# The second group norm of a four-layer convolution kernel: average ahead of the spectrum step, centring and fold inside steps, three steps at the boundary

**Trace summary.** How to read it: one execution, slowest core, us unless ns; L and a number is a source line. 1 busy time by engine, 2 the same in 40 slices (tenths; PEclk the granted TensorE clock), 3 DMA queues, 4 the chain that set the end, 5 groups by cost and what they waited for, 6 DMA issues and landing times.

```text
span 8434.2 us, 242282 instructions
## 1 busy us (share of the span) xinstructions
PE 7943.7 (94%) x93440; PEld 4687.9 (56%) x93440; DVE 5438.9 (64%) x9877; ACT 4106.7 (49%) x8130; POOL 1994.3 (24%) x2282
## 2 busy tenths in 40 slices
PE   3999999999999999999999999999999999999996
PEld 1455555555555555555555555555555555555565
DVE  3666776666766667766666766666666667666653
ACT  1445554445544455544455544455444555444552
POOL 1122212222212222212222212222122222122221
PEclk9999999999999999999999999999999999999998
DMA  4455656555556556566556565556565555665534
GB/s 100 94 117 109 131 115 128 118 115 115 124 120 130 112 111 124 118 128 126 115 110 125 116 128 122 114 113 127 116 130 112 116 122 115 127 126 114 108 69 99
DMA packets 2001422, 983.32 MB, mean 117 GB/s; under 512 B 1966037, under 2 KB 1966790, under 8 KB 2000198
## 3 DMA queue, kind: packets, MB, share of 16 engines
q1 hardware_dynamic: 1729350, 847.22, 48.7%
q10 hardware_dynamic: 270848, 119.57, 6.9%
HBM read 544.12 MB, written 528.73 MB: 127 GB/s over the span
## 4 chain that ended last, share of the span: by engine, by line
PE 78%; DVE 9%; DMA 7%; issue 3%; ACT 2%; SPq 2%; DVEq 0%; ACTq 0%; POOL 0%; POOLq 0%
PE PS L497 33%; PE PS L643 19%; PE PS L638 11%; PE PS L543 10%; DMA rows<-stage 5%; PE PS L582 5%; DVE ST L1006 1%; DVE A L1050 1%; DMA planes<-rows 1%; DVE stage L1050 1%; DVE z L1127 1%; SPq L389 1%; ACT stage L782 1%; DVE z L1141 1%; DVE ystage L1146 1%
## 5 line engine op out<-in xcount | busy, mean ns | idle before, releaser
L643 PE MATMUL PS<-Hb,P2w 64*64 64x448 f16 x25920 | 1890.1, 342 | 6.2 <-PE PS L643 1.6
L638 PE MATMUL PS<-Y,P3w 64*64 64x448 f16 x25920 | 1819.2, 343 | 28.7 <-DMA Y<-rowsy 16.2
L543 PE MATMUL PS<-A,PKw 128*128 128x448 f16 x8640 | 1662.4, 349 | 68.8 <-DVE A L1050 56.4
L497 PE MATMUL PS<-A,P1w 128*128 128x448 f16 x8064 | 1623.3, 354 | 17.5 <-DVE P1w L1079 17.5
L643 PEld LDWEIGHTS PS<-Hb,P2w 64*64 64x64 f16 x25920 | 1120.6, 105 | 595.1 <-issue 35.9
L782 ACT ACTIVATE last_tmp<-PS,PR 128x448 f32<-128x448 f32 (+1 forms) x480 | 295.1, 615 | 2217.4 <-PE PS L638 2217.4
L543 PEld LDWEIGHTS PS<-A,PKw 128*128 128x128 f16 x8640 | 811.6, 98 | 833.6 <-issue 54.1
L638 PEld LDWEIGHTS PS<-Y,P3w 64*64 64x64 f16 x25920 | 1041.1, 105 | 414.6 <-issue 129.2
L1114 DVE SCALAR_TENSOR_TENSOR X<-PS,PC,X 128x448 f32<-128x448 f32 (+1 forms) x480 | 316.6, 660 | 1415.9 <-PE PS L643 1415.9
L497 PEld LDWEIGHTS PS<-A,P1w 128*128 128x128 f16 x8064 | 753.1, 96 | 830.0 <-issue 67.6
L1006 DVE BATCH_NORM_STATS2 ST<-X 128x6 f32<-128x448 f32 (+1 forms) x1792 | 1044.6, 609 | 17.3 <-ACT X L782 17.3
(11 more groups left out here) (91 smaller groups left out, 8987.6 us busy)
## 6 DMA issues: line engine op xcount, KB each, us to landing
shifted<-stage SPq DMA_DIRECT2D x448, 232.0 KB, 4.6
moved<-shifted SPq DMA_DIRECT2D x2048, 50.8 KB, 2.2
A<-moved SPq DMA_DIRECT2D x448, 232.0 KB, 7.0
planes<-rows SPq DMA_DIRECT2D x512, 203.0 KB, 3.8
rowsy<-ystage SPq DMA_DIRECT2D x512, 199.5 KB, 3.4
X<-x SPq DMA_DIRECT2D x448, 224.0 KB, 4.2
Y<-rowsy ACTq DMA_DIRECT2D x352, 256.5 KB, 4.5
rows<-stage SPq DMA_DIRECT2D x384, 232.0 KB, 4.4
```

The lines of the kernel that those rows point to most:

```text
L497: mm = nc.tensor.matmul(dst, lhs, rhs, start=opens and t == 0, stop=t == len(terms) - 1)
L543: mm = nc.tensor.matmul(bank(PS[k % CB], n * W), lhs, rhs, start=t == 0, stop=t == len(terms) - 1)
L638: mm = nc.tensor.matmul(acc, lhs, rhs, start=opens[0] and t == 0, stop=closes[0] and t == n1 - 1)
L643: mm = nc.tensor.matmul(acc, lhs, rhs, start=opens[1] and t == n1, stop=closes[1] and t == n1 + n2 - 1)
```

**Starting point.**

- median of three runs: 8435.94 us (8429.1 to 8436.81)
- profiled execution: 8436.05 us, span 8434.2 us
- PE busy: 7943.7 us (94%)
- DVE busy: 5438.9 us (64%)
- ACT busy: 4106.7 us (49%)
- POOL busy: 1994.3 us (24%)
- chain that ended last: PE 78%, DVE 9%, DMA 7%, issue 3%, ACT 2%

**Reference program.**

```python
x = x + _L0_conv_ref(_gn(x), weight, bias, offsets)   # shift each channel, then 1x1 (einsum over channels)
x = x + _L1_conv_ref(_gn(x), K)                       # one 3x3 kernel, every channel alone
x = x + _L2_conv_ref(_gn(x), w1, ..., w2, ...)        # x + bn(conv3x3(prelu(bn(conv3x3(x))))) + haar edge(x)
x = x + _L3_conv_ref(_gn(x), weight, bias)            # rfft2, high-pass mask, 3x3 kernel in the spectrum, irfft2

def _gn(v, G=32, eps=1e-5):
    B_, C_, H_, W_ = v.shape
    g = v.reshape(B_, G, C_ // G, H_, W_)
    m = jnp.mean(g, axis=(2, 3, 4), keepdims=True)
    s = jnp.var(g, axis=(2, 3, 4), keepdims=True)
    return ((g - m) / jnp.sqrt(s + eps)).reshape(v.shape)
```

**Modification.** On TensorE the first average of the second group norm comes ahead of step 7 (it stood behind it), and the second average behind step 7. VectorE centres in the middle of step 6, after its z2, and takes the variance and the first two splits behind step 7; its fold is placed in the middle of step 8. ScalarE makes the splits 0 and 1 behind step 7 and folds behind step 8. The boundary has three steps, 7 to 9, and steps 10 to 18 run with conv1 chunks 0 to 8. The eight edge calls run with conv1 chunks 6 to 13 on TensorE; ScalarE's and GpSimd's last one comes behind the chunks.

```diff
--- before.py
+++ after.py
@@ -61,7 +61,7 @@
 W2SCALE = 64.0
 FFT_AT = 8
 FFT_L1 = K1 - FFT_AT
-FFT_GAP = 4
+FFT_GAP = 3
 FFT_C1 = STEPS - FFT_L1 - FFT_GAP
 PAIRS = K1 + 2
 L0_AT = 2
@@ -69,7 +69,7 @@
 GN0_AT = 7
 GATHERS = 6
 GN1_AT = 9
-EDGE_AT = 5
+EDGE_AT = 6
 SETUP_V = 21
 MSCALE = 8.0
 
@@ -275,7 +275,7 @@
 
         def edges_with(k):
 
-            return (k - EDGE_AT - 1,) if k >= EDGE_AT + 1 else ()
+            return (k - EDGE_AT - 1,) if EDGE_AT < k <= EDGE_AT + UNITS else ()
 
         def y_rows(u, par):
 
@@ -725,19 +725,17 @@
                         average(0, n, 1)
                     if back and k >= FFT_AT:
                         spectrum_step(b, k - FFT_AT)
-                if back:
-                    spectrum_step(b, FFT_L1)
                 if front:
                     eng.wait_ge(gv[0], due(n, 6, 6))
                 elif back:
                     eng.wait_ge(gv[3], due(b, 6, 6))
                 average(2, i, 0)
                 if back:
-                    spectrum_step(b, FFT_L1 + 1)
+                    spectrum_step(b, FFT_L1)
                 average(2, i, 1)
                 if back:
+                    spectrum_step(b, FFT_L1 + 1)
                     spectrum_step(b, FFT_L1 + 2)
-                    spectrum_step(b, FFT_L1 + 3)
                 for k in range(K0):
                     conv1(i, k)
                     if back and k < FFT_C1:
@@ -928,16 +926,13 @@
                 if back:
                     spectrum_step(b, FFT_L1)
                 split2(i, buf, 0)
+                split2(i, buf, 1)
                 if back:
                     spectrum_step(b, FFT_L1 + 1)
-                split2(i, buf, 1)
-                split2(i, buf, 2)
+                fold(2, i, P1w[:, 0, :], M1[:, :])
                 if back:
                     spectrum_step(b, FFT_L1 + 2)
-                fold(2, i, P1w[:, 0, :], M1[:, :])
-                if back:
-                    spectrum_step(b, FFT_L1 + 3)
-                for k in range(3, 7):
+                for k in range(2, 7):
                     split2(i, buf, k)
                 for k in range(K0):
                     if k >= 1:
@@ -957,6 +952,7 @@
                         load_y(b, 0)
                         load_y(b, 1)
                 conv1_hi(i, K0 - 1)
+                edges(i, buf, EDGES - 1, not back)
                 for q in range(PAIRS):
                     if back and q >= 2:
                         conv3(b, q - 2)
@@ -1114,7 +1110,7 @@
                 v.scalar_tensor_tensor(rows, bank(C2B[k % 3], n * W), PC[:, S2:S2 + 1], rows, op0=ALU.mult, op1=ALU.add)\
                     .then_inc(c2_ev, 1)
 
-            def spectrum_step(b, s):
+            def spectrum_step(b, s, middle=None):
                 inv = 1.0 / MSCALE
                 g = s - 1
                 if 0 <= g < FFTS:
@@ -1135,6 +1131,8 @@
                     eng.wait_ge(f_hi[1], due(b, 2 * FFTS, 2 * g + 2))
                     v.tensor_tensor(z2[:, g % 2, 1, :, 0:MASKED], zm[:, g % 2, :, :], z2[:, g % 2, 0, :, 0:MASKED],
                                     ALU.subtract).then_inc(f_lo[1], 1)
+                if middle:
+                    middle()
                 g = s - 2
                 if 0 <= g < FFTS:
                     eng.wait_ge(f_hi[2], due(b, FFTS, g + 1))
@@ -1187,24 +1185,24 @@
                         stats1(2, i, buf, K0)
                         aggregate(2, i)
                     if back and k >= FFT_AT:
-                        spectrum_step(b, k - FFT_AT)
+                        spectrum_step(b, k - FFT_AT, (lambda: center(2, i)) if k == K1 - 1 else None)
                     if front:
                         for c in split0_with(k - GN0_AT - 2):
                             split0(n, c)
+                if not back:
+                    center(2, i)
                 if back:
                     spectrum_step(b, FFT_L1)
-                center(2, i)
+                variance(2, i)
                 split2(i, buf, 0)
-                if back:
-                    spectrum_step(b, FFT_L1 + 1)
-                variance(2, i)
                 split2(i, buf, 1)
                 if back:
+                    spectrum_step(b, FFT_L1 + 1, lambda: fold(2, i, P1w[:, 1, :], M1[:, :], P1w[:, 0, :]))
+                else:
+                    fold(2, i, P1w[:, 1, :], M1[:, :], P1w[:, 0, :])
+                if back:
                     spectrum_step(b, FFT_L1 + 2)
-                fold(2, i, P1w[:, 1, :], M1[:, :], P1w[:, 0, :])
                 split2(i, buf, 2)
-                if back:
-                    spectrum_step(b, FFT_L1 + 3)
                 split2(i, buf, 3)
                 for k in range(K0):
                     if k >= 1:
@@ -1375,18 +1373,19 @@
                 if front:
                     inverse(0, n)
                 if back:
-                    for g in range(FFT_L1 - 1):
+                    for g in range(FFT_L1 - 2):
                         wrap(b, g)
                 inverse(2, i)
                 layer2_scales(i)
                 if back:
-                    for g in range(FFT_L1 - 1, FFT_L1 + FFT_GAP - 3):
+                    for g in range(FFT_L1 - 2, FFT_L1 + FFT_GAP - 3):
                         wrap(b, g)
                 for k in range(K0):
                     if back and k < FFT_C1:
                         wrap(b, FFT_L1 + FFT_GAP - 3 + k)
                     for e in edges_with(k):
                         edges(i, buf, e)
+                edges(i, buf, EDGES - 1)
                 for q in range(PAIRS):
                     if front and q == GN1_AT + 4:
                         inverse(1, n)
```

**Predicted.** VectorE was taken to set the pace up to the first conv1 chunk, TensorE once conv1 runs. Level boundary terms (0 us per image) plus 0.3 us per image for the edges, 9 us in all, gave 8445 us, range 8398 to 8485.

**Effect.** The edit cost 2.8% of the run time.

The changed kernel takes 8672.64 us (8664.45 to 8675.72), the kernel before 8435.61 us (8429.1 to 8436.81): ratio 1.0281, interval 1.0268 to 1.0294. That is 237 us, or 7.6 us for each of the 31 boundaries.

The account below looks back on a forecast made before the run.

Parts of the forecast that it names:

- The edges: Last edge behind the last conv1 chunk: banks must be emptied before the second conv2/conv3 pair; 0.3 us per image, 9 us in all.
- its bad case: Strongest way to a slower end: the bank wait before the second pair reaches 1.3 us per image, giving 8476 us.
- The fold: Boundary before conv1: VectorE's fold idles some 1.1 us for ScalarE's; in all level, 0 us per image, give or take 0.8.
- three matmuls (0.73 us): Before conv1: the z3 residue behind the fold holds the last three spectrum matmuls, 0.73 us.
- conv1 was to start 2.61 us earlier: End of the boundary: conv1 starts near 4015.15 instead of 4017.76, level with 2.63 us for the moved step.
- the 0.45 us of waiting before: Before conv1 in the kernel before: only 0.45 us of waiting for the fold was left.
- The average ahead and the centring inside: Boundary: the average's short matmul hides in the aggregate wait, centring finds its input ready; 0.9 us of VectorE idle time saved.
- The moved step: Fourth step leaves the boundary: 2.69 us of VectorE there, back as 2.63 us of TensorE inside conv1; worth about 0.1 us.

**Why the prediction was wrong.**

It forecast 8445 us, no clear difference, and the kernel took 8672.64. The main cause of the loss is the edge filter's calls one conv1 chunk later: with that alone the kernel took 1.0187 times as long as the kernel before (1.0170 to 1.0204), about 159 us, and in the changed kernel's own trace the wait and the half clock behind it come to some 160 us. The second is VectorE's fold in the middle of step 8, ahead of z3, its residue of the third stage: the whole change took 1.0276 times as long on another chip, and with the fold behind the step 1.0138 on a third. The rest of the change neither gained nor cost much.

**The edges, put at 0.3 us per image.** This is the step that failed most. The prediction saw that the last edge would have to be emptied behind the last conv1 chunk, and gave even its bad case only 1.3 us. TensorE waited 2.85 us per image (85.5 us over 30) before the second pair of conv2 and conv3, and behind that did 4.8 us of work at half clock on average (2.4 us lost). The size was set with no row of the edges at all. Those rows show one buffer g between ScalarE and GpSimd, so the last eviction has to wait for GpSimd to read the edge before it, and GpSimd is busy for up to 4.9 us per edge (1.07, 1.46 and 2.35 us) while an edge comes every 5.3 us. It isn't full: it waited 1.2 us for g before the fifth and the sixth edge. As these rows read, the two engines take turns on one buffer, and it is the turns that leave no room; no run has a second buffer, so this part isn't tested. From the g of the seventh edge to the end of the last one it took 5.5 us (4208.72 to 4214.24). Before the change the last conv1 chunk and the first pair (3.6 to 3.8 us each) ran over this chain, after it the first pair alone.

**The fold, called level.** The prediction weighed a removed step and less idling against the fold and came out at 0 us per image. The mechanism was seen: VectorE idle about 1.1 us (measured 1.26), z3 late. Two things were wrong. Only three matmuls (0.73 us) were put behind z3; it was fifteen, as the third stage overwrites the bank that VectorE reads for z3, and they took 2.28 us (4122.89 to 4125.17). And conv1 was to start 2.61 us earlier, which no terms are given for: those that are named (2.69 and 0.9 us saved, 1.1 and 0.73 us added, less the 0.45 us of waiting before) make 2.21 us. Counted from the start of step 6, conv1 began after 18.63 us with three steps (4106.54 to 4125.17), against 19.46 before with four (3998.30 to 4017.76): 0.83 us earlier, and the moved step costs 2.63 us inside conv1. That is 1.8 us per image lost up to there, with the half clock on the fifteen matmuls in it: waits at the boundary grew by 0.4 us per image only (234.7 to 247.6 us over the span).

**The clock, not in the sum.** The prediction priced idle time only. After the 2.02 us of waiting for z3 the granted clock stood at 0.50 for 5.50 us of full work, which lost 2.75 us, more than the wait. Over the whole span TensorE was busy 144.7 us longer for the same 93440 matmuls, 61% of the loss. The kernel before already had such a stretch at the boundary (4004.00 to 4007.40, clock 0.50). Over the whole trace the stretches at half clock went from 44 to 108, two more per image.

**The average ahead and the centring inside, put at 0.9 us saved.** No gain: with this order, four steps and the fold behind, the ratio was 1.0000 (0.9990 to 1.0009). The wait moved: TensorE now stands 1.59 us in front of the average until VectorE's aggregate is there (49.9 us more over the span), and less for z1 in exchange.

**The moved step, worth almost nothing.** In the change as it stands this held: the late edges alone took 1.0187, and the new order with its fold in step 8 but with four steps 1.0099, on one chip; together that is 1.0288, and the whole change with its three steps took 1.0276 on another and 1.0281 in the first timing. So the two costs hardly overlap, and the removed step brought about 0.1% (give or take 0.3). With the fold behind its step it was worth more: the three-step kernel with late edges took 1.0138 on that first chip of the experiments, the late edges alone 1.0187 and, on the other, the order alone 1.0000, which leaves about 0.5% less (give or take 0.26% by the three intervals), some 40 us or 1.3 us per image. Both are rests of a sum and no runs of their own; three steps alone can't be had, since with the edges back at their old chunks the kernel took 1.0559.

**What to carry to other kernels.**

When a stage moves one chunk later, read the rows of every engine in the chain that empties it, and ask how far each is behind: two engines that take turns on one buffer for nearly the whole period have no room, and the last chunk of work was their slack. Before putting work between two operations of a pipeline step, ask which banks the later one frees as well as what it feeds. And price a wait of TensorE with the half-clock stretch behind it: here the edge wait of 2.85 us brought 2.4 us more.

**What the runs showed of the hardware.**

Waits of 2.0 us (z3, with one of 1.29 us shortly ahead of it), 2.4 us (z1, before the change) and 2.7 us (edges) were followed by the clock at 0.50. The time lost at half clock was of the order of the wait: 2.75 us behind 2.02, and 2.4 us on average behind 2.85. The same wait does not always end in the same stretch: behind the edge wait of 2.6 to 3.1 us TensorE did between 2.6 and 6.0 us of work at half clock.

The chips differ: the kernel before took 8436 us on the first, 8516 us on the second and 8483 us on the third. The ratio of the whole change was the same on the two chips that timed it, 1.0281 on the first and 1.0276 on the third. There its trace is 38.5 us longer (8710.4 against 8671.9 us), and nearly all of that is waiting: TensorE waited 25.9 us more for VectorE's aggregates (129.5 to 155.4) and 10.3 us more for the loads of the spectrum's planes (42.8 to 53.1), and was busy only 3.8 us longer. Why those came later isn't shown, and the kernel before has no trace on the other chips.
